# Queries and keys of an attention stage stored by sample group instead of interleaved

**Profile.** How to read it: one execution, slowest core, us unless ns; L and a number is a source line. 1 busy time by engine, 2 the same in 40 slices (tenths; PEclk the granted TensorE clock), 3 DMA queues, 4 the chain that set the end, 5 groups by cost and what they waited for, 6 DMA issues and landing times. The chain is left out here.

```text
span 3324.0 us, 42334 instructions
## 1 busy us (share of the span) xinstructions
PE 3136.4 (94%) x16400; PEld 2631.1 (79%) x16400; DVE 1474.2 (44%) x2390; ACT 995.8 (30%) x1606; POOL 209.6 (6%) x275
## 2 busy tenths in 40 slices
PE   9999999998999999997999999999699999678886
PEld 7888888886888888886999999999688888346565
DVE  3222222223521152123666666656434433688882
ACT  3111111113511163123333333333232322444432
POOL 4000000000101130110000000000000000000000
PEclk9999999999999999998999999999699999889998
DMA  5222222233523373346212221221443332311000
GB/s 169 79 76 76 76 79 76 76 102 105 177 73 102 98 207 107 98 121 186 78 73 79 101 78 74 101 92 60 152 145 134 124 129 82 111 70 57 34 30 7
DMA packets 138970, 323.12 MB, mean 97 GB/s; under 512 B 22784, under 2 KB 55568, under 8 KB 132752
## 3 DMA queue, kind: packets, MB, share of 16 engines
q1 hardware_dynamic: 114032, 240.23, 21.7%
q0 software_dynamic: 24864, 81.89, 8.3%
HBM read 219.31 MB, written 102.76 MB: 97 GB/s over the span
## 5 line engine op out<-in xcount | busy, mean ns | idle before, releaser
L41 PE MATMUL psum<-w_hi,x_hi 128*128 128x512 f32 x1152 | 449.2, 390 | 7.6 <-DVE w_lo L205 7.6
L42 PE MATMUL psum<-w_lo,x_hi 128*128 128x512 f32 x1152 | 449.1, 390 | 0.0
L43 PE MATMUL psum<-w_hi,x_lo 128*128 128x512 f32 x1152 | 449.0, 390 | 0.0
L41 PE MATMUL psum<-h_hi,w_hi 128*128 128x512 f32 x1024 | 400.7, 391 | 3.5 <-DVE s_lo L502 3.2
L43 PE MATMUL psum<-h_hi,w_lo 128*128 128x512 f32 x1024 | 399.1, 390 | 0.0
L42 PE MATMUL psum<-h_lo,w_hi 128*128 128x512 f32 x1024 | 399.0, 390 | 0.0
L205 DVE TENSOR_TENSOR w_lo<-w_raw,w_hi 128x512 fp32r<-128x512 f32 x144 | 99.0, 692 | 559.9 <-ACT w_hi L171 559.7
L475 DVE TENSOR_TENSOR w_lo<-w_raw,w_hi 128x512 fp32r<-128x512 f32 x176 | 121.5, 691 | 441.5 <-ACT w_hi L417 440.8
L171 ACT ACTIVATE w_hi<-w_raw 128x512 fp32r<-128x512 f32 x144 | 90.8, 631 | 603.4 <-PE psum L43 603.4
L41 PEld LDWEIGHTS psum<-w_hi,x_hi 128*128 128x128 f32 x1152 | 216.8, 188 | 52.8 <-DVE x_lo L220 7.6
L42 PEld LDWEIGHTS psum<-w_lo,x_hi 128*128 128x128 f32 x1152 | 216.8, 188 | 45.1
(11 more groups left out here) (239 smaller groups left out, 6163.9 us busy)
## 6 DMA issues: line engine op xcount, KB each, us to landing
w_raw<-in_w SPq DMA_DIRECT2D x320, 256.0 KB, 2.7
y_scratch<-y_rows POOLq DMA_DIRECT2D x64, 256.0 KB, 2.3
z<-y_scratch POOLq DMA_DIRECT2D x16, 1024.0 KB, 6.1
oT_scratch<-o_hi SPq DMA_DIRECT2D x16, 1024.0 KB, 3.9
oT_scratch<-o_lo SPq DMA_DIRECT2D x16, 1024.0 KB, 5.9
oT_hi<-oT_scratch SPq DMA_DIRECT2D x16, 1024.0 KB, 10.3
oT_lo<-oT_scratch SPq DMA_DIRECT2D x16, 1024.0 KB, 11.7
ri_in<-RI_scratch SPq DMA_DIRECT2D x8, 2048.0 KB, 7.8
```

The costliest lines, as they stand in the source:

```text
L41: pe.matmul(out, a_hi, b_hi, start=start, stop=False)
L42: pe.matmul(out, a_hi, b_lo, start=False, stop=False)
L43: return pe.matmul(out, a_lo, b_hi, start=False, stop=stop)
```

**Timings so far.**

| | before |
|---|---|
| median of 3 runs | 3326.98 us (3326.91 to 3331.83) |
| the profiled execution's own time | 3325.58 us |
| its span in the trace | 3324.0 us |
| TensorE matmul busy | 3136.4 us (94%) |
| TensorE weight load busy | 2631.1 us (79%) |
| VectorE busy | 1474.2 us (44%) |
| ScalarE busy | 995.8 us (30%) |
| mean granted TensorE clock | 0.971 |
| attention's first and last score matmul start | 1598.6 and 2347.8 us |

**Computes.**

```python
def heads(t):
    return t.reshape(Bsz, N, H, HD).transpose(0, 2, 1, 3)
qr = heads(sr @ Wq_r.T + bq_r);  qi = heads(si @ Wq_i.T + bq_i)
kr = heads(sr @ Wk_r.T + bk_r);  ki = heads(si @ Wk_i.T + bk_i)
vr = heads(sr @ Wv_r.T + bv_r);  vi = heads(si @ Wv_i.T + bv_i)
ar = einsum('bhnd,bhmd->bhnm', qr, kr) + einsum('bhnd,bhmd->bhnm', qi, ki)
ai = einsum('bhnd,bhmd->bhnm', qi, kr) - einsum('bhnd,bhmd->bhnm', qr, ki)
mag = sqrt(ar ** 2 + ai ** 2 + 1e-08) * HD ** (-0.5)
w = softmax(mag, axis=-1)
out_r = einsum('bhnm,bhmd->bhnd', w, vr);  out_i = einsum('bhnm,bhmd->bhnd', w, vi)
```

**Modification.** Queries and keys get the group as a dimension outside of token and sample (`[.., G, N, 32]` for `[.., N, BLK]`), so the operands of a score matmul are side by side in SBUF. The two engines that write them out of PSUM read PSUM in that order, with a step of two elements. The inputs s, the values and the sums stay as they are.

```diff
+def by_group(x):
+    return x.rearrange("p (n b g) -> p g n b", n=N, g=2)
...
-        q_r = [sb(f"q_r_{part}", [P, DT, N, BLK], F32R) for part in ("hi", "lo")]
-        q_i = [sb(f"q_i_{part}", [P, DT, N, BLK], F32R) for part in ("hi", "lo")]
-        k3 = [sb(f"k3_{part}", [P, DT, 3, N, BLK], F32R) for part in ("hi", "lo")]
+        q_r = [sb(f"q_r_{part}", [P, DT, G, N, 32], F32R) for part in ("hi", "lo")]
+        q_i = [sb(f"q_i_{part}", [P, DT, G, N, 32], F32R) for part in ("hi", "lo")]
+        k3 = [sb(f"k3_{part}", [P, DT, 3, G, N, 32], F32R) for part in ("hi", "lo")]
...
-            return (q_r[x][:, dt], k3[x][:, dt, 1], q_i[x][:, dt], k3[x][:, dt, 0])[m].rearrange("p n q -> p (n q)")
+            return (q_r[x][:, dt], k3[x][:, dt, 1], q_i[x][:, dt], k3[x][:, dt, 0])[m]
...
-                                    ks = k3[y][lanes, dt, first:first + 2].rearrange("p c n q -> p c (n q)")[:, :, g::2]
+                                    ks = k3[y][lanes, dt, first:first + 2, g].rearrange("p c n b -> p c (n b)")
                                     mm = pe.matmul(bank[:, 2 * jj + odd, 256 * d:256 * d + 256],
-                                                   group(q[x][lanes, dt], g), ks,
+                                                   q[x][lanes, dt, g].rearrange("p n b -> p (n b)"), ks,
                                                    start=(n, x, y) == (0, 0, 0), stop=(n, x) == (1, 1))
...
-                        a = act.activation(dest(0, m, dt), bank[:, j, d * 256:(d + 1) * 256], ACT.Identity,
+                        a = act.activation(dest(0, m, dt), by_group(bank[:, j, d * 256:(d + 1) * 256]), ACT.Identity,
                                            bias=bqk[:, m, dt:dt + 1])
...
-                        a = dve.scalar_tensor_tensor(out=dest(1, m, dt), in0=bank[:, j, d * 256:(d + 1) * 256],
+                        a = dve.scalar_tensor_tensor(out=dest(1, m, dt), in0=by_group(bank[:, j, d * 256:(d + 1) * 256]),
                                                      scalar=bqk[:, m, dt:dt + 1], in1=dest(0, m, dt).bitcast(F32),
                                                      op0=ALU.add, op1=ALU.subtract)
...
-                            k_i, k_n = (k3[x][:, 2 * pair:2 * pair + 2, c].rearrange("p d n q -> p d (n q)") for c in (0, 2))
+                            k_i, k_n = (k3[x][:, 2 * pair:2 * pair + 2, c].rearrange("p d g n b -> p d (g n b)") for c in (0, 2))
```

**After the run.** The edit saved 2.4% of the run time.

The kernel after takes 3245.63 us (median; 3244.02 to 3246.0) against 3326.94 us before: 81 us less, a ratio of 0.9755 with a 95% interval of 0.974 to 0.9769. The prediction was 3250 us.

What follows compares the result with a forecast made beforehand. TensorE was taken to bound the time where the change acts; 79 us over fifteen blocks plus about 1.5 us from the last made some 80 us, with 3 us allowed for late landings: 3250 us, range 3232 to 3305.

Steps and rivals of the forecast that it cites:

- TensorE bounds the attention stage: Sixteen passes over blocks of 64 samples: TensorE hardly stands idle, so a score matmul's cost goes straight into the span.
- The price of a pair: Score matmul pairs, 0.23 us apart against 0.12 for projections: removing the step saves 5.3 us per block, 79 over fifteen.
- About 1.5 us in the last block: Last block: VectorE picking the scores sets the pace, so only about 1.5 us is gained there.
- 3 us lost to late landings of the next block's input: Next block's s lands at 5.5 us, the shorter score stage ends at about 5.8; 3 us allowed in all.
- Over 10 us of room: Weights for the sums are ready at 1769.7, TensorE finishes projections after 1780.14: over 10 us of room.
- The other side: Score pairs: 0.23 us is two 0.115 us matmuls in turn or weight loads sharing a path; about 3330 us; slower 0.07.
- Stepped reads of PSUM by ScalarE and VectorE may get slower: PSUM reads with a step of two: even if slower, they stay behind projections of 2.9 us per bank.

**Why the prediction was right.**

The main cause of the 81 us is the step in the moving data of the score matmuls. These run in pairs, one matmul on each half of the 128 rows. A pair over 256 columns of keys that takes every second element was followed by the next after 0.23 us; with the keys side by side, after 0.12 us. With the keys alone stored by group the kernel took 3244.94 us, as with the whole change (3245.63 us); with the queries alone stored by group it took 3326.42 us, no different from the kernel before, which took 3329.26 us beside these two runs. The queries' part of the change is worth nothing measurable.

Point by point:

- *TensorE bounds the attention stage, so a cheaper score matmul shortens the span.* Right. A block of 64 samples went from 49.23 to 43.94 us, and from block to block TensorE waits for other engines or transfers only once, in a gap that makes the first step 0.5 us longer than the other fourteen.
- *The price of a pair falls from 0.23 to the 0.12 us of a projection matmul with as many columns; over the 48 pairs of a block that is 5.3 us, and 79 us over fifteen blocks.* Right: 5.29 us a block. What made this readable beforehand was a second matmul in the same profile with as many columns, as many columns of weights to load and no step.
- *About 1.5 us in the last block, where VectorE sets the pace.* Nearly: the score stage is some 5 us shorter there, but TensorE's wait for the softmax weights that VectorE makes grew from 10.5 to 13.6 us, which leaves about 2 us.
- *3 us lost to late landings of the next block's input.* Too much: 0.5 us, in the first block alone. This and the last block make about 3 of the 4 us by which the time came out below the forecast of 3250 us; but single executions of the kernel before lie up to 8 us apart (3324.2 to 3331.83 us), so a difference of 4 us shows little.
- *Over 10 us of room between the softmax weights being ready and TensorE needing them for the weighted sums.* Less than forecast: they are ready at 1703.60 + 2.50 = 1706.10 us and used at 1713.84, which leaves 7.7 us. VectorE did finish earlier, but by less than TensorE gained; the room shrank and still sufficed.
- *The other side: the two matmuls of a pair take turns, or their two weight loads share one path.* Both are out. In the kernel before with 32 of a block's 96 score matmuls left out, lone matmuls at full clock were 0.23 us apart, as pairs are, so the two of a pair run at the same time; and the 0.12 us between pairs holds with both weight loads in it.
- *Stepped reads of PSUM by ScalarE and VectorE may get slower.* Hardly: 481 and 476 ns against 475 and 476 ns before, and no wait came of it.

The Trainium skill, "Advanced Engine Details and Errata", section "SBUF Cachelines", says that SBUF has lines of 16 bytes and that at least two hits on a line are needed to absorb the latency of an access. A step of two 4-byte elements makes two hits on each such line, so if two are also enough, the change would bring nothing by that rule. The measurement differs (0.23 us against 0.12 us for 256 columns), and it decides.

**What to carry to other kernels.**

Compare the start-to-start distance of a suspected matmul with that of another one in the same profile with as many columns; a factor of two is worth a look at how its moving data lies. Lay out the moving operand side by side first, and let the engine that writes it out of PSUM do the reordering, which was all but free here; a stepped weight load can stay as long as the matmul beside it covers it. Tested here is one case, a step of two 4-byte elements in matmuls of 64 rows; other steps, types and heights are not. When a stage that bounds the span is halved, see what had been loading behind it: here the next input's landing was left with 0.7 us of room.

**What the runs showed of the hardware that was not expected.**

With two thirds of the score matmuls of the kernel before left (both matmuls of a pair in 16 of 48 places, one in the others), TensorE was as busy in the score stage as before, 11.04 of 11.04 us, yet its granted clock fell from 1.00 to 0.50, the 1.2 GHz level, some 5 us into the stage. The mean was 0.90 in every stretch of 50 us of the attention stage, where the kernel before had 1.00. It came back some 4 us into the projections, which use all rows. So leaving out work made the kernel slower, by 26 us (3355.26 against 3329.26 us, the first from one run). The matmuls left out are the only difference between the two kernels; why their absence brought the clock down is not shown.

The fall shows one thing more. At 0.50 the stepped score matmuls still start 0.23 us apart (1756.20, 1756.43), as at 1.00 (1753.41, 1753.64), while the side-by-side ones of the projections go from 0.12 to 0.21 us. So the step costs a factor of two at the high level and hardly anything at the low one: this points to the reading of 256 stepped columns, not the granted clock, as what sets the 0.23 us, though no run here measures that reading by itself.
